# Graph network, first layer: a second source tile fetched by TensorE in one turn of three

### What does this kernel compute?

```python
h = jnp.maximum(_layernorm(x, axis=-1), 0.0)
h_s = s @ lin1_ws * a * _inv(S_IN)          # node rows, scalars
h_v = einsum('nci,cd->ndi', v, lin1_wv) * a[:, :, None] * _inv(V_IN)
hid = jax.nn.silu(edge_scalars @ fc_w1 * _inv(R))
w = hid @ fc_w2 * _inv(FC_HID)              # 224 weights per edge
w1, w2, w3, w4, w5 = jnp.split(w, [64, 128, 160, 192], axis=-1)
es, ev = h_s[edge_src], h_v[edge_src]       # the fetch of source rows
m_s1 = w1 * es * e0
m_v1 = (w2 * es)[:, :, None] * e1[:, None, :]
...
agg_s = segment_sum(mid_s, edge_dst) ; agg_v = segment_sum(mid_v, edge_dst)
o_s, o_v = agg_s @ lin2_ws ..., agg_v @ lin2_wv ...
x = x + gated(sc + o)
```

### What was edited?

In the first layer, in the turn p = 1 of each period, the last tile of stage 0 is now also fetched by TensorE, beside that of stage 2. Its comparison stands on VectorE in stage 2 of the turn before (p = 0), its `find` on TensorE at the head of stage 3 of that turn, ahead of the stage's edge weights, and its `put` on ScalarE in stage 3. GpSimd gathers one tile less in that turn. The one-hot buffer and the PSUM place are shared by both fetches, so the comparison for stage 2 waits for the `find` of stage 0. The row of source numbers loaded each turn grows from one tile's to two. ScalarE's shares of rows (`SHARES`) are unchanged.

```diff
--- before.py
+++ after.py
@@ -84,8 +84,8 @@
 
 
 PICKED = ((2,), (0, 2))
-MORE_AT = ((), (0,1,2))
-PICK_ROWS = ((2,), (0, 1, 2))
+MORE_AT = ((1,), (0, 1, 2))
+PICK_ROWS = ((0, 2), (0, 1, 2))
 
 PERIOD = 3
 LEAD = ITERS % PERIOD
@@ -654,6 +654,10 @@
                     return then.index(u), nxt
                 return None
 
+            def more_next(p):
+
+                return own_weights and p >= -1 and (p + 1) % PERIOD in more_at
+
             def fetched(p, s, u):
 
                 return u in picks_of(p) and not (own_weights and s is not None and not UNROLL <= s < GROUPS - UNROLL)
@@ -872,7 +876,8 @@
                             act.wait_ge(prod_done, 2 * UNROLL * f + 2 * free)
                         else:
                             act.wait_ge(agg_done, UNROLL * f + free)
-                    nc.scalar.activation(g[:, slot(-1, u, TILES - 1), :], found_at[:, i, 0:D], ACT.Copy).then_inc(found_copied, 1)
+                    nc.scalar.activation(g[:, slot(-1, u, TILES - 1), :], found_at[:, 0 if own_weights else i, 0:D],
+                                         ACT.Copy).then_inc(found_copied, 1)
 
                 def row_part(f, it, o, s, p, e, k):
 
@@ -896,9 +901,11 @@
                                                  ACT.Copy).then_inc(acc1_clear, 1)
                         if o == 1:
                             if fetched(p, s, 2):
-                                put(f, p, e, 2, 0, 0, s == 1)
+                                put(f, p, e, 2, picks_of(p).index(2), 0, s == 1)
                             else:
                                 act.sem_inc(found_copied, 1)
+                        if o == UNROLL - 1 and more_next(p):
+                            put(f, p, e, 0, 0, 1, False)
                     else:
                         if s == 0:
                             put(f, p, e, 0, 0, 0, True)
@@ -951,7 +958,7 @@
                     if not fresh:
                         dve.wait_ge(found, m if own_weights else m - 1)
                     wide = [P, NT, P]
-                    nc.vector.tensor_tensor(match[layer][i], wanted.unsqueeze(1).to_broadcast(wide),
+                    nc.vector.tensor_tensor(match[layer][0 if own_weights else i], wanted.unsqueeze(1).to_broadcast(wide),
                                             node_id_sb[:].unsqueeze(2).to_broadcast(wide),
                                             ALU.is_equal).then_inc(match_done, 1)
 
@@ -1039,13 +1046,15 @@
                             products(f, it, o, 0, s, p, e)
                             if tiles_of(s) == TILES:
                                 products(f, it, o, 1, s, p, e)
+                            if o == UNROLL - 2 and more_next(p):
+                                compare(f, p, e, 0, 0, 1, False)
                             if o == UNROLL - 1 and s != GROUPS - 1:
                                 if s == GROUPS - 1 - UNROLL:
                                     dve.wait_ge(named_in[layer], 16 * f + 32)
                                     dve.sem_inc(named_read, 1)
                                     dve.sem_inc(match_done, 1)
                                 else:
-                                    compare(f, p, e, 2, 0, 1, False)
+                                    compare(f, p, e, 2, 1 if more_next(p) else 0, 1, False)
                     if s is None or 1 <= s <= GROUPS:
                         turn(f, o - 1, None if s is None else s - 1)
                     if s == GROUPS:
@@ -1099,7 +1108,9 @@
                     if s is None or s >= 2:
                         pe.wait_ge(turn_done, UNROLL * f + (o - 1))
                     if own_weights and o == 0 and fetched(p, s, 2):
-                        pe.wait_ge(found_copied, f + 1)
+                        pe.wait_ge(found_copied, pick_number(f, p, e, picks_of(p).index(2)) + 1)
+                    if own_weights and o == UNROLL - 2 and more_next(p):
+                        pe.wait_ge(found_copied, pick_number(f, p, e, 0, 1) + 1)
                     if o % UNROLL == 1 and (s is None or s >= UNROLL):
 
                         pe.wait_ge(lin2_copied, f)
@@ -1132,10 +1143,10 @@
 
 
                     if own_weights and not first:
-                        pe.wait_ge(turn_done, UNROLL * f - 1)
+                        pe.wait_ge(turn_done, UNROLL * f + (1 if nxt else -1))
                     pe.wait_ge(match_done, pick_number(f, p, e, i, nxt) + 1)
                     for t in range(NT):
-                        last = nc.tensor.matmul(found_at[:, i, 0:D], match[layer][i][:, t, :], H[:, t, :],
+                        last = nc.tensor.matmul(found_at[:, 0 if own_weights else i, 0:D], match[layer][0 if own_weights else i][:, t, :], H[:, t, :],
                                                 start=(t == 0), stop=(t == NT - 1))
                     last.then_inc(found, 1)
 
@@ -1159,9 +1170,11 @@
                             find(f, p, e, *pick_after(o, s, p, 1))
                     elif o == 1:
                         if fetched(p, s, 2):
-                            find(f, p, e, 0, 0, s == 1)
+                            find(f, p, e, picks_of(p).index(2), 0, s == 1)
                         else:
                             pe.sem_inc(found, 1)
+                    elif o == UNROLL - 1 and more_next(p):
+                        find(f, p, e, 0, 1)
                     if own_weights:
                         if s == 0:
                             hidden(f, 0, 0)
```

### Where does the old version spend its time?

How to read it: one execution, slowest core, us unless ns; L and a number is a source line. 1 busy time by engine, 2 the same in 40 slices (tenths; PEclk the granted TensorE clock), 3 DMA queues, 4 the chain that set the end, 5 groups by cost and what they waited for, 6 DMA issues and landing times.

```text
span 3055.6 us, 58996 instructions
## 1 busy us (share of the span) xinstructions
PE 2200.5 (72%) x16922; PEld 1782.3 (58%) x16922; DVE 1384.3 (45%) x2837; ACT 179.0 (6%) x413; POOL 1405.0 (46%) x1498
## 2 busy tenths in 40 slices
PE   6677676767767766767767567787777778778778
PEld 4354444544544544544444367686777767678677
DVE  4444444445345344444445733443443444444343
ACT  3100000000000000000000300000000000000000
POOL 3344444443444443444443455455554554555552
PEclk7787787878787777877787778898898888889888
DMA  5212222221222122221221211111121121111112
GB/s 173 70 55 60 61 59 66 62 66 53 61 65 61 53 58 57 64 61 52 66 64 49 80 48 51 49 51 52 49 53 51 49 54 47 49 52 51 50 52 56
DMA packets 113339, 181.97 MB, mean 60 GB/s; under 512 B 31272, under 2 KB 80720, under 8 KB 112848
## 3 DMA queue, kind: packets, MB, share of 16 engines
q0 software_dynamic: 70272, 120.03, 14.8%
q1 hardware_dynamic: 35592, 55.14, 5.6%
q10 hardware_dynamic: 7112, 2.94, 0.4%
HBM read 170.94 MB, written 7.05 MB: 58 GB/s over the span
## 4 chain that ended last, share of the span: by engine, by line
PE 64%; issue 26%; DVE 5%; another core or an unknown queue 2%; ACTq 1%; DVEq 1%; ACT 0%; DMA 0%; POOL 0%; POOLq 0%
PE w_ps L1138 21%; PE sums L1123 12%; PE sums L1127 9%; PE sums L1138 7%; PE w_ps L1091 6%; PE sums L1148 4%; PE hid_ps L1077 3%; DVE work L988 2%; DVE work L982 1%; ACTq L724 1%; DVEq L1013 0%; PE sums L567 0%; DVE work L996 0%; PE w_ps L595 0%
## 5 line engine op out<-in xcount | busy, mean ns | idle before, releaser
L832 POOL DMA_INDIRECT g<-node_table,src x1453 | 1379.4, 949 | 1561.3 <-DVE work L982 695.4
L1123 PE MATMUL sums<-work,sel 128*32 128x160 f32 x6448 | 451.5, 333 | 414.3 <-issue 399.4
L1138 PE MATMUL w_ps<-H,work 128*128 128x160 f32 x2900 | 466.6, 312 | 250.0 <-issue 249.8
L1123 PEld LDWEIGHTS sums<-work,sel 128*32 128x32 f32 x6448 | 265.5, 118 | 641.2 <-issue 598.9
L1138 PEld LDWEIGHTS w_ps<-H,work 128*128 128x128 f32 x2900 | 430.8, 199 | 275.8 <-issue 275.7
L1007 DVE STREAM_TRANSPOSE turned<-sums 128x160 f32<-128x160 f32 x232 | 80.4, 347 | 939.7 <-PE sums L1123 351.6
L988 DVE TENSOR_TENSOR work<-w_ps,g 128x384 f32<-128x384 f32 (+3 forms) x693 | 298.7, 459 | 266.6 <-PE w_ps L1091 152.3
L1127 PE MATMUL sums<-g,sel 128*128 128x160 f32 x1612 | 285.9, 335 | 31.0 <-issue 30.6
L954 DVE TENSOR_TENSOR acc<-mixed,node_id_sb 128x3200 f32<-128x3200 f32 x54 | 188.6, 3492 | 234.7 <-PE w_ps L1138 225.0
L1127 PEld LDWEIGHTS sums<-g,sel 128*128 128x128 f32 x1612 | 270.0, 220 | 42.2 <-issue 41.5
L1091 PE MATMUL w_ps<-fc_sb,work 64*128 64x224 f32 x1612 | 264.6, 436 | 40.4 <-DVE work L982 19.6
(11 more groups left out here) (103 smaller groups left out, 725.5 us busy)
## 6 DMA issues: line engine op xcount, KB each, us to landing
g<-node_table SPq DMA_DIRECT2D x2304, 0.6 KB
g<-node_table ACTq DMA_DIRECT2D x2304, 0.6 KB
feat<-edge_feat_dram SPq DMA_DIRECT2D x60, 512.0 KB
g<-node_table,src POOLq DMA_INDIRECT x1453
named<-src_rows_dram SPq DMA_DIRECT2D x30, 192.0 KB
X<-x_dram SPq DMA_DIRECT2D x5, 400.0 KB, 6.3
named<-src_rows_dram SPq DMA_DIRECT2D x30, 64.0 KB
sh<-edge_sh_dram SPq DMA_DIRECT2D x1, 1624.0 KB
```

What stands on the lines that cost most here:

```text
L832: nc.gpsimd.indirect_dma_start(out=g[:, slot(p, u, j), :], out_offset=None, in_=table[layer], in_offset=bass.IndirectOffsetOnAxis(ap=src[: ...
L1123: last = nc.tensor.matmul(sums[at, o % 2, 0:width].rearrange("p (m n) -> p m n", n=WIN), sel[:, o % 2, j, at], row, tile_position=(0, k * ...
L1138: last = nc.tensor.matmul(found_at[:, i, 0:D], match[layer][i][:, t, :], H[:, t, :], start=(t == 0), stop=(t == NT - 1))
```

### How fast was the old version?

| what | value |
|---|---|
| median of 3 runs | 3061.49 us (3060.09 to 3062.58) |
| profiled execution, its own time | 3057.46 us |
| its span | 3055.6 us |
| busy: TensorE matmul (PE) / weight load (PEld) | 2200.5 us (72%) / 1782.3 us (58%) |
| busy: VectorE (DVE) / ScalarE (ACT) / GpSimd (POOL) | 1384.3 us (45%) / 179.0 us (6%) / 1405.0 us (46%) |
| chain that ended last | PE 64%, issue 26%, DVE 5% |

### What was predicted before the run?

The prediction took the first layer to be bound by work handed round ScalarE, TensorE, VectorE and GpSimd, with the find exposed: 8.73 - 1.26 - 1.57 = 5.9 us, times nine = 53 us, giving 3113 us, range 3085 to 3140 us.

### Faster or slower?

Run time went up by 1.4%.

The changed kernel takes 3102.56 us (3098.3 to 3111.22, 6 runs) against 3060.79 us (3053.92 to 3064.66, 6 runs) for the kernel before, measured together. The two medians are 41.8 us apart, a quotient of 1.0136; the ratio worked out from the single runs is 1.0145, with a 95% interval of 1.0124 to 1.0165. Per period of three turns the medians give 41.8 / 9 = 4.6 us.

A forecast was written before the change was run, and what follows sets the result against it.

The forecast's parts named there:

- added comparison on VectorE: In stage 2, the comparison falls into VectorE's wait for TensorE's slow sums and should cost nothing.
- The price of the find: Ahead of stage 3's edge weights on TensorE, 25 products add 8.73 us at good speed in each of nine periods.
- The edge weights behind it: Stage 3's edge weights on TensorE run nearer 1.78 us than 3.35 us behind the find, giving back 1.57 us.
- The gather saved: One GpSimd gather less shortens a burst and ScalarE's issue beside it by up to 0.95 + 0.31 = 1.26 us.
- what ends the slow sums: In stage 2, TensorE's sums end only when ScalarE's row issue ends, so the find cannot slip under it.
- The place: The find stands exactly between stage 2's slow sums and stage 3's edge weights, so it lies on the critical ring.
- The strongest other side: Find free inside ScalarE's row issue, shortened in both slow stages: 23 us back, 3039 us; chance of faster by over 0.2% 0.08.

### Why was the prediction right, and where it was not?

The prediction said slower, by 52 us to 3113 us with a range of 3085 to 3140 us; measured were 3102.56 us against 3060.79 us, 41.8 us more.

**Main cause: the added find is TensorE time of which little is covered.** The change lets TensorE fetch one more tile of source rows in each of nine periods of three turns, with 25 products (the find), ahead of the edge weights of the turn's last stage (stage 3). The prediction priced the find at 8.73 us, exposed because it stands between slow sums and those edge weights. This holds. The find took 9.48 us in the changed kernel, VectorE's products started behind it after 6.54 us of idling, and stage 3 grew from 10.1 to 16.6 us. With one product instead of 25, and everything else of the change left in, the kernel took 3038.86 us, 63.7 us less. In that run the added comparison on VectorE, which the prediction put at nothing, was still there, so at most little is due to it; only where the sums before the find run fast does the find wait for it, 4.93 us in one turn of nine. The price of the find was 0.75 us short. The prediction took 8.73 us for good speed, but moved behind the edge weights the same find ran in 6.96 us at a granted clock of 1.00, and behind the slow sums in 9.48 us at 0.74.

**The edge weights behind it.** The prediction gave back 1.57 us because they would run faster behind a find. They did: 1.78 us in place of 3.35 us, and 3.35 us again once the find was cut to one product. Around them the granted clock changes between stage 2, where TensorE crawls, and stage 3, where it is busy. Stretches of the changed kernel, of one core (columns: stretch, its length, busy us and records of PE, PEld, DVE, ACT, POOL, then PEclk, DMA share, GB/s):

```profile
751.40:773.50 22.10, 11.16 (x72) 6.25 (x70) 9.74 (x19) 0.60 (x1) 12.33 (x13) 0.66 0.25 74
773.50:796.90 23.40, 19.13 (x188) 14.88 (x188) 15.21 (x34) 1.50 (x3) 6.62 (x7) 0.86 0.10 24
```

The mean granted clock (PEclk) is 0.66 in the first, a mix of the 1.2 and the 2.4 GHz level, and 0.86 in the second. The Trainium skill, page "TensorE: Matmul & The Clock Gate", section "Part 1: The HAM clock gate", says that the array falls to half its clock when idle and is released by sustained work. The trace agrees: 3.35 us behind the crawl against 1.78 us behind the find.

The stage does not show this term as the prediction had it. Stage 3 grew by 6.5 us, not by 9.48 - 1.57 = 7.9 us. In the kernel before, VectorE reached the first product 3.8 us after the end of the sums, since its own transposition, additions and selection stood between (1266.11 to 1269.89 us in the rows below), and the edge weights were not what it waited for. In the changed kernel those steps run beside the find, and the first product comes 10.4 us after the sums (770.74 to 781.15 us).

**The gather saved: right for the burst, short for what follows it.** The prediction gave back one gather's slot, 1.26 us a period. A stage begins with its selection, an operation of VectorE. From stage 1's selection to the end of the last gather beside stage 2, the kernel before took 30.9 us and the changed one 29.6 us, which is that slot. But stage 3's selection then came 6.0 us after the last gather where it had come after 6.7 us (711.85, 742.77 and 749.46 us before; 737.85, 767.48 and 773.52 us after). In stages this is 2.7 us less in stage 1 and 0.8 us more in stage 2, so 1.9 us. Two runs bear on it. With one product of the find the kernel lies 23.2 us below the kernel before (2.6 us a period); with the nine gathers left out and no find it took 3050.83 us, 11.2 us (1.2 us a period) below the 3062.05 us measured beside it. In the seven turns of nine in which both keep the usual pattern, they give 1.8 and 1.7 us a turn. The sum by the stages is 6.5 - 1.9 = 4.6 us, times nine = 41 us, where the prediction had 5.9 us and 53 us: it charged 0.7 us too much for the find with its edge weights and gave back 0.6 us too little for the gather.

**The step that failed: what ends the slow sums.** The prediction said that the find could not slip under ScalarE's row issue (the twelve single-row DMAs beside stage 2) because the sums ahead of it end only when that issue ends. The conclusion stood, the reason did not. In the changed kernel ScalarE's twelve rows ended at 760.09 us while the sums went on to 770.67 us, past the start of GpSimd's last gather at 766.53 us. With four gathers in place of 13 and the same twelve rows, the sums ran in 2.29 us and the kernel took 3019.39 us. The prediction read one turn of the kernel before, of a kind (p = 2) that the change does not touch. There the burst (GpSimd's 13 gathers in a row) ended at 860.29 us and the row issue at 862.76 us, so that the sums (till about 864 us) seemed to follow the later one. The turns p = 0 of the same trace tell the two apart. In one of them the rows end at 1259.12 us and the sums crawl on, also before ScalarE's next rows start at 1263.38 us (columns: start us, us, engine, line, operation, [idle before]):

```profile
1247.60 11.52 ACTq L724 DMA_DIRECT2D g<-node_table  x12
...
1261.38 0.95 POOL L832 DMA_INDIRECT g<-node_table,src  x1 [0.31 <-issue]
1262.70 0.43 PE L1123 MATMUL sums<-work,sel 128*32 128x160 f32 x1 [1.00 <-issue]
1263.38 5.18 ACTq L724 DMA_DIRECT2D g<-node_table  x12
...
1264.84 1.27 PE L1123 MATMUL sums<-work,sel 128*32 128x160 f32 x10 [0.26 <-issue]
...
1268.88 1.09 DVE L936 TENSOR_TENSOR sel<-mixed,sh 128x896 f32<-128x896 f32 x1
...
1269.89 0.88 DVE L988 TENSOR_TENSOR work<-w_ps,g 128x384 f32<-128x384 f32 x2
```

Over the nine turns p = 0 of the kernel before, stage 3's selection starts 6.5 to 7.0 us after the end of the last gather, but anywhere from 4.4 to 9.8 us after the end of the row issue.

**The place.** The prediction argued from the find's place ahead of the edge weights. Moved behind them, the same find left the kernel at 3102.62 us. Of the two places that were tried neither is cheaper: ahead, it holds up the edge weights of stage 3, and behind, it holds up the next sums, which then meet GpSimd's next burst. Whether a third place would cover it is not shown.

**The strongest other side** was that the find would hide inside the slow stretch and 23 us come back. In eight of nine periods the find began only when that stretch was over. In the ninth the sums of stage 2 had run at speed (3.96 us) and the find waited 4.93 us for its comparison; it was not hidden there either. A return of 23 us did appear once 24 of the find's 25 products were left out, through gains of 1.8 us a turn in seven turns and of 5 to 8 us in two others whose slow stretch had moved, and not by a find that hides.

### What carries over to other kernels?

Moving work from an engine that waits (GpSimd idled 12 us for products here) to the one that the others wait for can cost most of its length: here, of 9.5 us of TensorE time, 6.5 us showed in the stage, against a gather that was worth 1.2 to 2.6 us. Before reading a wait as hidden under a neighbour, find a second trace or turn in which the two candidate neighbours end apart. Here other turns of the same trace had it, and the one turn that was read misled. And where a stretch runs at the low clock, part of an added piece of work is paid back by the work behind it; read both prices from rows.

### What was not expected of the hardware?

TensorE's sums slow from 56 records in 2.29 us beside four gathers to 56 records in 17.8 us while GpSimd issues 13, although they take nothing from those gathers. Each gather removed gave back about 1.0 us of kernel time (83.2 us for 81, in one run). The Trainium skill, page "SBUF — State Buffer", section "Who interferes with whom", names the port pair of VectorE and GpSimd as the only source of contention at SBUF. The slow sums are TensorE's, so either their cause lies outside SBUF or the rule does not hold here; the runs do not tell which, and the wait is shown as "issue", a wait for nothing that the profile records. The fetching of instructions by DMA does not pace these records: from 759 to 771 us of the changed kernel, while the sums crawl, its trace has no packet on the instruction queues. ScalarE's own row DMAs are slowed by the same burst, 8.71 us for twelve beside 13 gathers in the changed kernel (16.31 us in a turn of the kernel before) and 4.70 us beside four.
